# A cross-attention kernel on one core: a new order of the first loads, and one head division and one normalisation moved ahead on VectorE

### Which function is being tuned?

```python
def layer0(x, ctx, mask):
    h = layer_norm(x, ln1_w, ln1_b)
    q = heads(h @ q_w + q_b)          # (4, 16, 256, 16)
    k = heads(ctx @ k_w + k_b)
    v = heads(ctx @ v_w + v_b)
    s = where(mask, q @ k.T / 4, float32.min)
    o = softmax(s) @ v
    x = x + merge(o) @ cproj_w + cproj_b
    y = gelu_tanh(layer_norm(x, ln2_w, ln2_b) @ fc_w + fc_b)
    return x + y @ proj_w + proj_b

def layer1(x, ctx):
    # twice: x += cross_attention(layer_norm(x), ctx), 16 heads of 128
    # then:  x += gelu(layer_norm(x) @ w_fc1 + b_fc1) @ w_fc2 + b_fc2
    ...
```

### What does the change do?

The group 3 unit becomes unit 6 and the output weights unit 7, so that the ring and the casts take them in this order. SyncE asks for group 2, group 3 and batch 1 first, then for the sixteen output pieces, the contexts and inputs of batches 2 and 3, and last for the sixteen pieces of the value bias. ScalarE casts unit 6 before the loop and the output weights in step 1, and GpSimd follows. VectorE divides unit 14's heads in step 15, ahead of the casts of the MLP (`gelu_hi`), where it did so after them, and TensorE's transposes for it (`heads0`) stand after the first MLP product of that step. In the tail, `first_normalised(1, last)` stands one value sum and one remainder earlier.

```diff
-KQ0_UNIT = [1, 4, 5, 7]
-O0_UNIT, FIRST_LO = 6, 3
+KQ0_UNIT = [1, 4, 5, 6]
+O0_UNIT, FIRST_LO = 7, 3
-L0_FROM = {1: 0, 2: 1, 3: 2, 4: 3, 5: 4, 7: 6}
+L0_FROM = {1: 0, 2: 1, 3: 2, 4: 3, 5: 4, 6: 6}
@@ SyncE
             sp.dma_start(cols[:, :], cols_d).then_inc(cols_loaded, 16)
+            sp.dma_start(mask_raw[:, :], mask_d).then_inc(mask_loaded, 16)
+            sp.sem_inc(raw_loaded[0], 16)
             first_unit(2)
             first_unit(3)
-            sp.dma_start(mask_raw[:, :], mask_d).then_inc(mask_loaded, 16)
-            sp.sem_inc(raw_loaded[0], 16)
             first_unit(4)
-            sp.dma_start(rows[:, :, :], rows_d.partition_broadcast(P)).then_inc(rows_loaded, 16)
-            for h in range(H):
-                ...  # v0_bias, sixteen loads
-            for b in range(1, B):
-                batch_ctx(b)
-                batch_x(b)
+            sp.wait_ge(first_lo, 1)
+            first_unit(5)
+            batch_x(1)
+            sp.wait_ge(first_lo, 2)
+            first_unit(6)
+            batch_ctx(1)
             ...  # semaphores seeded
-            sp.wait_ge(first_lo, 1)
-            first_unit(5)
-            sp.wait_ge(first_lo, 2)
+            sp.dma_start(rows[:, :, :], rows_d.partition_broadcast(P)).then_inc(rows_loaded, 16)
+            sp.wait_ge(first_lo, 3)
             ...  # the output weights, sixteen loads
-            sp.wait_ge(first_lo, 3)
-            first_unit(7)
+            for b in range(2, B):
+                batch_ctx(b)
+                batch_x(b)
+            for h in range(H):
+                ...  # v0_bias, sixteen loads
@@ GpSimd
-            first_lo_part(ROUND_L0, 4)
-            for u in range(5, UNITS):
+            for u in range(4, O0_UNIT):
                 first_lo_part(ROUND_L0, u)
-                if u == 5:
+            for n in range(STEPS):
+                if n == 1:
+                    first_lo_part(ROUND_L0, O0_UNIT)
                     output_bias(0, range(2))
-            for n in range(STEPS):
@@ ScalarE
             first_hi_part(ROUND_L0, 5)
+            first_hi_part(ROUND_L0, 6)
             context_hi(1)
             for n in range(STEPS):
                 ...
-                if n == 0:
-                    first_hi_part(ROUND_L0, 6)
-                    first_hi_part(ROUND_L0, 7)
                 if n == 1:
+                    first_hi_part(ROUND_L0, O0_UNIT)
@@ VectorE
-                if 1 < n <= NU + 1:
+                if 1 < n < NU:
                     contexts0(n - 2)
...
+                    if n == NU - 1:
+                        contexts0(n - 1)
                     for i in range(NB_FC1):
                         gelu_hi(b, i)
...
             tail_values(1)
+            first_normalised(1, last)
             tail_values(2)
             odd_values_lo(A1, 0, 1)
-            first_normalised(1, last)
@@ TensorE
-                if 1 < n:
+                if 1 < n < NU:
                     heads0(n - 2)
...
                         first_fc1(b, i)
+                        if n == NU - 1 and i == 0:
+                            heads0(n - 1)
```

More of the change, by code:

```diff
@@ L38 @@
 RING = 4
-KQ0_UNIT = [1, 4, 5, 7]
-O0_UNIT, FIRST_LO = 6, 3
+KQ0_UNIT = [1, 4, 5, 6]
+O0_UNIT, FIRST_LO = 7, 3
 V0_COL, O0_COL = O_COL, O_COL + UNIT
-L0_FROM = {1: 0, 2: 1, 3: 2, 4: 3, 5: 4, 7: 6}
-L0_COL = {1: 0, 2: V0_COL, 3: V0_COL + D, 4: UNIT, 5: 2 * UNIT, 6: O0_COL, 7: 3 * UNIT}
+L0_FROM = {1: 0, 2: 1, 3: 2, 4: 3, 5: 4, 6: 6}
+L0_COL = {1: 0, 2: V0_COL, 3: V0_COL + D, 4: UNIT, 5: 2 * UNIT, 6: 3 * UNIT, 7: O0_COL}
 VW = HD0 + 2
@@ L423, in _ @@
             sp.sem_inc(raw_loaded[O0_UNIT % RING], 16)
-            sp.wait_ge(first_lo, 3)
-            first_unit(7)
+            for b in range(2, B):
+                batch_ctx(b)
+                batch_x(b)
+            for h in range(H):
+                to, of = head_rows(h)
+                n, g = _COLS["v0"][0] + h // GROUP, h // (2 * GROUP)
+                sp.dma_start(v0_bias[to, g:g + 1], cols_d[of, n:n + 1], allow_slow_non_contiguous=True)\
+                    .then_inc(v0_bias_loaded, 16)
             with sp.Fori(1, ROUNDS) as g:
```

### Where does the old version spend its time?

One profiled execution on the slowest core, in us unless ns is written; L12 is line 12 of the kernel. 1 busy time (PEld: TensorE's weight loads), 2 busy tenths in 40 slices (PEclk: granted clock), 3 DMA queues, 4 the chain that ended last, 5 costly groups with the idle time before them and its releaser, 6 DMA issues.

```text
span 886.1 us, 18161 instructions
## 1 busy us (share of the span) xinstructions
PE 818.3 (92%) x6140; PEld 730.5 (82%) x6140; DVE 599.8 (68%) x1169; ACT 531.9 (60%) x1229; POOL 359.0 (41%) x534
## 2 busy tenths in 40 slices
PE   4788998888899999999999977999999999999798
PEld 3667877677799899899989866998999899898688
DVE  4677676365676777677677765776776777677754
ACT  3556464634875676486577554774865776586432
POOL 2343322645533543353355344433533533443500
PEclk9699999999999999999999999999999999999999
DMA  5420000200100010010130000101101100010000
GB/s 193 164 74 25 1 2 21 63 14 1 36 25 25 28 34 25 24 47 12 36 132 26 25 13 12 37 18 32 48 14 37 33 26 24 14 47 1 1 24 25
DMA packets 17785, 31.89 MB, mean 36 GB/s; under 512 B 2481, under 2 KB 6066, under 8 KB 17202
## 3 DMA queue, kind: packets, MB, share of 16 engines
q1 hardware_dynamic: 17138, 26.77, 9.9%
q10 hardware_dynamic: 576, 4.19, 1.2%
HBM read 29.91 MB, written 1.05 MB: 35 GB/s over the span
## 4 chain that ended last, share of the span: by engine, by line
PE 75%; DVE 10%; issue 5%; ACT 4%; POOL 3%; SPq 2%; DMA 0%; ACTq 0%; DVEq 0%; POOLq 0%
PE ps_proj L1471 15%; PE ps_proj L1473 14%; PE ps_proj L1472 14%; PE ps_trans L1506 6%; PE ps_score L1471 4%; PE ps_score L1472 4%; PE ps_score L1473 4%; PE ps_ctx L1471 3%; PE ps_ctx L1472 3%; PE ps_ctx L1473 3%; DVE shift L1107 3%; PE ps_score L1606 1%; DVE stats L953 1%; POOL x_sb L467 1%; PE ps_score L1594 1%
## 5 line engine op out<-in xcount | busy, mean ns | idle before, releaser
L476 POOL TENSOR_SCALAR probs<-probs,rden 128x256 f32<-128x256 f32 x256 | 119.5, 479 | 233.8 <-DVE rden L1005 233.2
L660 ACT ACTIVATE probs<-ps_score,nmax 128x257 f32<-128x257 f32 x256 | 118.2, 471 | 4.6 <-DVE nmax L999 4.5
L447 POOL TENSOR_TENSOR w_lo<-w_raw,w_hi 128x512 fp32r<-128x512 f32 x72 | 93.8, 1304 | 60.5 <-ACT w_hi L627 60.5
L902 ACT ACTIVATE pt_hi<-ps_trans 128x512 fp32r<-128x512 f32 x128 | 76.9, 600 | 49.6 <-PE ps_trans L1506 49.3
L1411 DVE TENSOR_TENSOR pt_lo<-ps_trans,pt_hi 128x512 fp32r<-128x512 f32 x128 | 87.6, 685 | 23.4 <-ACT pt_hi L902 23.4
L999 DVE TENSOR_REDUCE nmax<-ps_score 128x2 f32<-128x514 f32 x128 | 86.6, 677 | 4.1 <-POOL x_sb L467 4.0
L1471 PE MATMUL ps_proj<-ht_hi,w_lo 128*128 128x512 f32 (+1 forms) x196 | 80.6, 411 | 7.4 <-DVE ht_lo L993 4.2
L1506 PE MATMUL ps_trans<-ident,probs 128*128 128x128 f32 x512 | 77.1, 273 | 4.9 <-DVE pt_lo L1411 4.7
L748 ACT ACTIVATE v_hi<-tmp 128x512 fp32r<-128x512 f32 x64 | 40.3, 632 | 63.9 <-DVE tmp L1179 63.9
L1471 PE MATMUL ps_score<-kt_hi,qt_lo 128*128 128x258 f32 x256 | 72.9, 285 | 5.3 <-DVE qt_lo L1366 3.9
L1471 PE MATMUL ps_ctx<-pt_hi,v_lo 128*128 128x256 f32 x256 | 74.4, 291 | 0.7 <-DVE cx_lo L1377 0.7
(11 more groups left out here) (190 smaller groups left out, 2491.3 us busy)
## 6 DMA issues: line engine op xcount, KB each, us to landing
w_raw<-in_weights SPq DMA_DIRECT2D x86, 256.0 KB, 2.7
vrow<-in_vrows ACTq DMA_DIRECT2D x2, 1024.0 KB, 5.3
x_sb<-in_x SPq DMA_DIRECT2D x4, 256.0 KB, 3.8
ct_raw<-in_ctxt SPq DMA_DIRECT2D x4, 256.0 KB, 4.0
vtmp<-in_vrows ACTq DMA_DIRECT2D x1, 1024.0 KB, 7.1
xn<-in_vrows ACTq DMA_DIRECT2D x1, 1024.0 KB, 8.0
rows<-in_rows SPq DMA_DIRECT2D x1, 640.0 KB, 5.7
out<-x_sb SPq DMA_DIRECT2D x2, 256.0 KB, 2.2
```

The lines of the kernel that those rows point to most:

```text
L447: nc.gpsimd.tensor_tensor(w_lo[:, c:c + UNIT], w_raw[:, u % RING, :], w_hi[:, c:c + UNIT].bitcast(f32), ALU.subtract).then_inc(w_lo_ready, 1)
L476: last = nc.gpsimd.tensor_scalar(e, e, rden[:, n % LIVE, c:c + 1], 1.0, ALU.mult, ALU.mult)
L660: last = nc.scalar.activation(probs[:, n % LIVE, c, 0:width], score_banks(n, width)[:, c, :], ACT.Exp, bias=nmax[:, n % LIVE, c:c + 1], ac ...
L902: nc.scalar.activation(pt_hi[:, n % 2, :], ps_trans[:, :], ACT.Copy).then_inc(A.pt_hi, 1)
```

### How fast was the old version?

| | |
|---|---|
| median of 3 runs | 890.81 us (888.23 to 890.9) |
| the profiled execution | 887.95 us, span 886.1 us |
| mean granted clock of TensorE | 0.987 of full speed |
| TensorE, matmuls | 818.3 us busy, 92% |
| VectorE | 599.8 us busy, 68% |
| ScalarE | 531.9 us busy, 60% |
| GpSimd | 359.0 us busy, 41% |

### What happened to the run time?

Change in run time: -1.1%.

The changed kernel takes 880.53 us in the median (879.5 to 882.45), the kernel before 890.86 on the same occasions: a ratio of 0.9886 with a 95% interval of 0.9852 to 0.9921, that is 7.0 to 13.2 us less. The profiled execution took 879.85 us with a span of 878.0 us, 8.1 us less than the profiled execution before.

The account below looks back on a forecast made before the run. Before 200 us it saw a chain through TensorE, VectorE and ScalarE in program order, afterwards TensorE as the bound. Taking away 6.25 us at the start and 2 us near the layer's end, 8.25 us, it predicted 882.5 us, 879 to 887.

Parts of the forecast that it names:

- SyncE's order makes ScalarE idle 4.27 and 1.98 us at the start; 6.25 us go.: First layer: ScalarE's idling ahead of the fifth unit's cast and two casts before the first exponential goes, 6.25 us in all.
- It is the sixteen bias loads that stand ahead.: Start of SyncE's queue: sixteen small bias loads take 7.42 us before the other contexts and the fifth unit are asked for.
- The other loads should still precede their first use.: First layer: loads now asked for later should still land before they are needed; no time was taken off for them.
- contrary case: Late loads, above all feed-forward weights, stall ScalarE some 6 us in the second step; earlier normalisation blocks VectorE 2 us: about 891 us.
- the term for the start: First layer: 4.27 and 1.98 us of ScalarE's idling ahead of weight casts removed, 6.25 us in all.
- The division and the normalisation, 2 us together.: Layer's end: unit 14's division (0.67, about 0.5 us) and the 1.68 us normalisation move earlier; together 2 us, under face value.
- After that TensorE sets the pace and the shift stays.: After the first layer's end TensorE sets the pace, so the whole shift of 8.25 us should stay.

### Why was the prediction right, and where its terms were off?

**The main cause is the order of the first loads.** With the loads, units and casts changed alone the kernel took 883.14 us against 890.87, a ratio of 0.9926 (0.9902 to 0.9949); with the division moved alone 888.21 us against 891.91, 0.9958 (0.994 to 0.9975). The whole change has 0.9886 (0.9852 to 0.9921). The prediction was 882.5 us, 879 to 887, and 880.53 was measured. The direction and the range held, and the late requests and the late division were causes as forecast. One step failed, that no other load would come too late, and the normalisation brought almost nothing; that the sum came so close all the same is in part luck, because the errors cancel.

**"SyncE's order makes ScalarE idle 4.27 and 1.98 us at the start; 6.25 us go."** Both waits went. The first exponential moved from 31.03 to 23.23 us, by 7.80, more than the sum. By ScalarE's timeline the rest comes from a wait for the product for unit 2 (2.30 us where it was 4.14) and from one weight cast fewer ahead of that exponential, about 0.6 us, against a new wait of 1.11 us for TensorE's scores. The shorter wait is mostly TensorE's speed: ahead of the product for unit 2 it had idled 4.41 us, and then its 256-column products started 0.21 us apart in a stretch of granted clock 0.50 (1.2 GHz); without the idle time they started 0.12 us apart at 1.00 (2.4 GHz), and the product took about 1.8 us instead of 3.1. The prediction saw that idle time as the same delay as ScalarE's, which it is, but not what it cost in clock. The Trainium skill, "TensorE: Matmul & The Clock Gate", section "Wait — 56ns, not 53.3ns?", gives back-to-back starts of N ÷ 1.2 GHz at the lower level and N ÷ 2.4 GHz plus 2.5 ns at the upper; for 256 columns that is an estimate of 0.213 and 0.109 us. The measured 0.21 agrees with the first, and the measured 0.12 lies about a tenth above the second.

**"It is the sixteen bias loads that stand ahead."** Only as a part. With these sixteen loads alone put back in front, the fifth unit was asked for at 12.41 us and ScalarE did not wait for it. In the kernel before it was asked for at 19.10: 7.42 us of bias loads, some 3 us of six contexts and inputs, and another 3 us of semaphore seeding had added up. Of the 5.75 us that the new order of the loads brought at the last exponential, 2.29 came with the exchange of the last two units alone, which takes a wait and the casts directly ahead of the first exponential away; the other 3.46 with the earlier requests. Which of the loads moved behind the fifth and sixth units matters most beyond that was not tried one by one. The Trainium skill, "DMA: Bandwidth & Descriptors", section "Issuing engines are not separate DMA queues", calls the time to initiate a DMA "usually small relative to the DMA itself". For one load this case agrees: its issue took about 0.46 us, and a small load landed 1.7 to 2.6 us after it. But issues in one queue add up: sixteen took 7.4 to 7.7 us, so for a row of small loads the issue time is the larger one.

**"The other loads should still precede their first use."** This step failed. The MLP weights, now asked for from 33.06 us, behind the bias loads, made ScalarE wait 2.44 and 1.34 us in step 1, and the lead of 7.39 us at the second exponential fell to 5.84 at the third and to 5.56 at the last. With four MLP units asked for ahead of the bias loads both waits vanished and the lead at the last exponential was 7.35. The prediction had named this as its contrary case, with some 6 us; it was under 2. So the term for the start, 6.25, ended at 5.56 between these two traces: more was gained than counted, and part was given back. A second trace of the old order of loads had its last exponential 1.33 us later, so 6.25 and 5.56 do not differ by more than the scatter; the two waits for the MLP weights are shown all the same, since they go with the order of the requests.

**"The division and the normalisation, 2 us together."** From the last exponential to the first maximum of the next layer's scores the kernel before took 58.89 us and the changed one 56.90, 1.99 us less. The split was wrong: the division has nearly all of it. The prediction counted only the fourth cast ahead of it and its own length, 0.67 and 0.5 us, but TensorE had idled 2.40 us for it. Moved alone it shortened the stretch by 1.75 us. In two kernels with the division in its old place TensorE's clock fell behind that idle time, and the stretch took 60.48 and 60.29 us, so against those the division is worth over 3 us. The normalisation put back lengthened the stretch by 0.1 to 0.2 us only. By the program the value sum that the normalisation overtakes frees the very bank into which TensorE then transposes the normalised rows; in the changed kernel TensorE waited 0.24 us for that sum and 0.74 for the next, where it had waited 1.68 for the normalisation.

**"After that TensorE sets the pace and the shift stays."** Nearly: 7.55 us at the scores' maximum against 8.25 forecast, and 8.1 at the end of the profiled runs. The last 0.5 us appeared between about 500 and 545 us, where no line of the program differs; whether it is TensorE's clock was not tried. The medians differ by 10.3 us, with an interval from 7.0 to 13.2 that holds the 8.1 of the traces.

### What carries over to other kernels?

The price of a load is where its request stands in its queue: count the issues, and the semaphore writes, that precede it in the same program, and when one group of loads is moved to the end, look for the first use of what now stands behind it. An idle time of TensorE costs more than its length if the clock falls after it (here 2.64 us of idling and then 1.6 us of slower work), so a small operation that another engine can do in an idle gap ahead of its long casts may bring more than its own duration. To find out what a part of a change brought, compare distances between two events of the same trace, not only end times, which in this kernel differ by some microseconds between runs of the same program.

### What did the runs show that was not expected?

- TensorE's clock fell in some executions and not in others at the same place of a program part that they share. The wait for unit 14's division, 2.40 us in the kernel before and 2.64 in two kernels with only the loads or only two units changed, was followed by full speed in the first, by granted clocks of 0.72 and 0.59 with the loads changed, and of 0.77 and 0.55 with the two units exchanged. With the loads changed it cost about 1.6 us (58.89 against 60.48 us from the last exponential to the scores' maximum).
- From 4 to 12 us after the first maximum of the second layer's scores, three of eight profiles (the changed kernel with the bias loads back in front, the one with MLP weights asked for ahead of them, and the kernel before with the division moved) had a granted clock of 0.70 to 0.87, where the other five had 1.00. The fourth weight cast after the scores' maximum is then about 1.55 us later in all three (20.26 to 20.31 us after the maximum against 18.71). This is as large as the 1.69 us by which the earlier request for the MLP weights brought that maximum forward, and in the profiled run it hides that gain.
- A load of 0.1 KB occupied SyncE's queue as long as one of 16 KB: sixteen took 7.42 us and 7.57 us in the kernel before, and the loads of 256 KB ahead of them 0.34 to 0.47 us each.
